# Tile 0 of the attention values computed turned, its row sums by matmuls with ones, 64 columns wide, the value bias on GpSimd, and a new order of the lists

## The edit

Tile 0's values are computed with the value rows as weights and the exponentials as moving data, so that they land turned (head dimension on partitions, four heads side by side in four column tiles). The row sums come from matmuls with a matrix of ones, 64 columns wide. The results go straight to the output projection's operand `oT` through a reciprocal and a product on VectorE, one pair for batches 0 to 2 and one for batch 3. The transposes of tile 0 and their eviction by ScalarE go. The value bias is added to the kept values by GpSimd, for all tiles. Tile 1's moves are made batch by batch, tile 2's wait for the last of tile 0's, tile 3's for the end of tile 1's values. The lists of all engines and the PSUM banks' rotation are rewritten.

```diff
@@ -58,7 +58,7 @@
         wq = sb("wq", [P, NG, H])
         vecs = sb("vecs", [P, 8, NG])
         packed = sb("packed", [P, 2 * NG * H + NG * S + H + S])
-        row_in = sb("row_in", [P, 2, H])
+        row_in = sb("row_in", [P, 3, H])
...
@@ -92,6 +92,8 @@
         resid = sb("resid", [P, NK, H])
         rinv = sb("rinv", [P, NH])
+        first_rinv = sb("first_rinv", [P, NG, P])
+        ones = sb("ones", [P, HD])
...
@@ -112,14 +114,16 @@
         flat0 = bank[0][:].rearrange("p a b -> p (a b)")
         values_v = flat0[:, 0:NH * HV].rearrange("p (h d) -> p h d", d=HV)
         u_bank = bank[1][S:P, 1, 0:P]
+        first_oT, first_sums = [bank[0][:, i].rearrange("p (g t) -> p g t", g=NG)[:, :, 0:P - TO] for i in range(2)]
+        last_oT, last_sums = [bank[1][:, 1, NG * TO * i:NG * TO * i + NG * TO].rearrange("p (g t) -> p g t", g=NG) for i in range(2)]
         turn_bank = bank[1][:, 0, :].rearrange("p (g t) -> p g t", g=NG)
         pairs = [(0, 0), (1, 0), (0, 1), (0, 2), (0, 3), (1, 1), (1, 2), (1, 3)]
-        y_bank = [unit[2 * len(pairs) % NS][:, 0, :]] + [unit[2][:, 2, :]] * (NK - 1)
+        first_y = unit[2 * len(pairs) % NS][:, 0, :]
+        y_bank = [first_y] + [unit[2][:, 2, :]] * (NK - 1)
         z_bank = unit[0][0:S, 0, 0:B]
         out_bank = [unit[1][:, 2 * i, :] for i in range(2)]
         program_bank = unit[1][:, 2, 0:B]
         mod_bank = unit[1][:, 0]
-        shift_unit = unit[2 * len(pairs) % NS][S:P, 2, 0:1]
         clock_bank = unit[2][P - HD:P, 0:2].rearrange("p a b -> p (a b)")
...
@@ -227,17 +232,18 @@
             return NG * (h % NJ) + h // NJ
-        singles = [("context", 0, 0), ("x", 0, 1), ("keys", 0, 0), ("context", 1, 1), ("queries", 0, 0), ("x", 1, 1),
-                   ("x", 2, 0), ("queries", 1, 1), ("keys", 1, 0), ("context", 2, 1), ("queries", 2, 0), ("context", 3, 1),
-                   ("x", 3, 0), ("keys", 2, 1), ("keys", 3, 1), ("queries", 3, 0), ("values", 1, 1), ("values", 2, 0),
-                   ("values", 0, 1), ("first values", 0, 0), ("values", 3, 1), ("setup", 0, 1), ("first turned", 0, 1)]
+        singles = [("context", 0, 0), ("x", 0, 1), ("keys", 0, 2), ("context", 1, 0), ("queries", 0, 3), ("x", 1, 1),
+                   ("queries", 1, 0), ("context", 2, 1), ("keys", 1, 0), ("keys", 2, 1), ("x", 2, 0), ("x", 3, 1),
+                   ("queries", 2, 0), ("queries", 3, 1), ("context", 3, 0), ("keys", 3, 0), ("values", 3, 1), ("setup", 0, 0),
+                   ("values", 0, 1), ("shift", 0, 0), ("values", 1, 0), ("values", 2, 1), ("first values", 0, 0), ("last values", 0, 1)]
         def bank_number(what, n):
             return [m for w, i, m in singles if (w, i) == (what, n)][0]
         def bank_of(what, n):
-            return bank[bank_number(what, n)]
+            m = bank_number(what, n)
+            return bank[m] if m < 2 else unit[2][:, 2 * (m - 2):2 * (m - 2) + 2]
...
@@ -248,7 +254,7 @@
         def single_read(what, n):
             return {"context": cT_done, "x": xT_done, "keys": k_done, "queries": q_done, "values": v_done,
-                    "setup": [wu_done]}[what][n]
+                    "setup": [wu_done], "shift": [bu_done], "first values": [first_scaled]}[what][n]
...
-            sp.dma_start(row_in[:], rows.unsqueeze(0).broadcast_to([P, 2, H])).then_inc(rows_in, 16)
+            sp.dma_start(row_in[:], rows.unsqueeze(0).broadcast_to([P, 3, H])).then_inc(rows_in, 16)
...
@@ -310,13 +316,20 @@
             sp.wait_ge(near_turned, 2)
             move(0, 0, 0, first_moved[0])
+            sp.wait_ge(near_turned, 2)
+            move(0, 1, 0, second_moved[0])
             sp.wait_ge(near_turned, 4)
             move(0, 0, 1, first_moved[1])
+            sp.wait_ge(near_turned, 4)
+            move(0, 1, 1, second_moved[1])
             sp.wait_ge(near_turned, 6)
             move(0, 0, 2, first_moved[2])
             sp.wait_ge(near_turned, 8)
             move(0, 0, 3, first_moved[3])
-            for q in range(1, NJ):
+            for b in range(2, B):
+                move(0, 1, b, second_moved[b])
+            sp.wait_ge(first_moved[3], 16 * NJ)
+            for q in range(2, NJ - 1):
                 move_all(0, q, near_moved[q])
             def store(k):
@@ -329,6 +342,7 @@
             sp.wait_ge(later_psum, B)
+            move_all(0, NJ - 1, near_moved[NJ - 1])
             for b in range(B):
...
@@ -371,24 +385,37 @@
                                               ALU.subtract, ALU.mult)
                 last.then_inc(done, 1)
+            def shift_values(b):
+                pool.wait_ge(rows_in, 16)
+                pool.wait_ge(v_done[b], 1)
+                kept = v_aug[:, b, :, :, 0:HD]
+                pool.tensor_tensor(kept, kept, row_in[:, 2].rearrange("p (h d) -> p h d", d=HD).unsqueeze(1).broadcast_to([P, NC, NH, HD]),
+                                   ALU.add).then_inc(v_done[b], 1)
+
+            def add_output_bias(first, last):
+                pool.wait_ge(rows_in, 16)
+                pool.wait_ge(resid_in, 16 * B)
+                pool.tensor_tensor(resid[:, first:last], resid[:, first:last],
+                                   row_in[:, 0:1].broadcast_to([P, last - first, H]), ALU.add).then_inc(resid_pre, 1)
+
             deviations(0, 2, c_moments[0], c_rstd[0])
             deviations(0, 0, x_moments[0], x_rstd[0])
             deviations(1, 2, c_moments[1], c_rstd[1])
             deviations(1, 0, x_moments[1], x_rstd[1])
-            normalise(x_in, 1, 0, x_rstd[1], x_normed[1])
-            deviations(2, 0, x_moments[2], x_rstd[2])
-            deviations(3, 2, c_moments[3], c_rstd[3])
             deviations(2, 2, c_moments[2], c_rstd[2])
             normalise(c_in, 2, 2, c_rstd[2], c_normed[2])
             deviations(3, 0, x_moments[3], x_rstd[3])
+            deviations(2, 0, x_moments[2], x_rstd[2])
+            normalise(x_in, 2, 0, x_rstd[2], x_normed[2])
+            normalise(x_in, 3, 0, x_rstd[3], x_normed[3])
+            deviations(3, 2, c_moments[3], c_rstd[3])
             normalise(c_in, 3, 2, c_rstd[3], c_normed[3])
-            normalise(x_in, 3, 0, x_rstd[3], x_normed[3])
-
-            pool.wait_ge(rows_in, 16)
-            pool.wait_ge(resid_in, 16 * B)
-            for first, last in ((0, 1), (1, NK)):
-                pool.tensor_tensor(resid[:, first:last], resid[:, first:last],
-                                   row_in[:, 0:1].broadcast_to([P, last - first, H]), ALU.add).then_inc(resid_pre, 1)
+            add_output_bias(0, 1)
+            add_output_bias(1, NK)
+            shift_values(3)
+            shift_values(0)
+            shift_values(1)
+            shift_values(2)
             def deviation2(k):
                 pool.wait_ge(stats2_done, k + 1)
...
             def keep_values(b):
                 act.wait_ge(v_psum[b], 1)
-                act.wait_ge(v_ones, 1)
+                act.wait_ge(v_ones, 2)
                 act.activation(v_aug[:, b, :, :, 0:HD], bank_of("values", b)[:].rearrange("p c (h d) -> p c h d", d=HD),
                                ACT.Identity).then_inc(v_done[b], 1)
-
-            def keep_turned_first():
-                act.wait_ge(vecs_in, 16)
-                act.wait_ge(laterT_psum, NJ)
-                for g in range(NG):
-                    last = act.activation(oT[:, g], turn_bank[:, g], ACT.Identity, bias=bv[:, g:g + 1])
-                last.then_inc(laterT_done, 1)
             def setup_input():
                 act.wait_ge(wu_psum, 1)
...
@@ -481,37 +501,35 @@
                 last.then_inc(row_exp[c][u], 1)
             context(0)
-            states(0)
             keys(0)
             context(1)
             queries(0)
             states(1)
-            states(2)
             exponentials(0, 0, 0)
             exponentials(0, 0, 1)
             context(2)
+            keys(1)
             exponentials(1, 0, 0)
-            context(3)
+            keys(2)
             exponentials(1, 0, 1)
+            states(3)
             exponentials(0, 1, 0)
             exponentials(0, 1, 1)
-            states(3)
-            keys(3)
+            context(3)
+            queries(3)
             exponentials(0, 2, 0)
             exponentials(0, 2, 1)
-            keep_values(1)
+            keep_values(3)
             exponentials(0, 3, 0)
-            keep_values(2)
             keep_values(0)
             exponentials(0, 3, 1)
             exponentials(1, 1, 0)
-            keep_values(3)
+            keep_values(1)
             exponentials(1, 1, 1)
             exponentials(1, 2, 0)
             exponentials(1, 2, 1)
-            keep_turned_first()
+            exponentials(1, 3, 0)
             exponentials(1, 3, 1)
-            exponentials(1, 3, 0)
...
@@ -527,6 +545,7 @@
             dve.memset(minus_half[:], -0.5).then_inc(consts_dve, 1)
             dve.memset(table_seed[:], 0.0).then_inc(consts_dve, 1)
             dve.memset(mean_weight[:], 1.0 / T).then_inc(consts_dve, 1)
```

(141 more changed lines are left out.)

## The computation

```python
x1 = builder_state + _mha(_layernorm(builder_state), _layernorm(base_state), W_qkv, b_qkv, W_o, b_o)   # 8 heads of 32
#   scores = q k^T / sqrt(32); attn = softmax(scores); out = attn @ v;  v = kv @ Wv.T + bv
xn = _layernorm(x1, g2, beta2)
U = (xn @ W_in.T + b_in) @ Bmat                       # [B, T, 64]
def step(s, u_t):
    s = silu(s @ A.T) + u_t
    return (s, s)
_, states = scan(step, zeros, U)                      # T = 256 steps, one after the other
return x1 + states @ Cmat + (program_probs.mean(axis=1) @ W_prog.T + b_prog)[:, None, :]
```

## Where the time went without the edit

| what | value |
|---|---|
| median of 3 runs (range) | 194.13 us (193.81 to 194.27) |
| the profiled execution: its time, span of its slowest core | 193.88 us, 192.1 us |
| busy in the span: TensorE (PE), VectorE (DVE), ScalarE (ACT), GpSimd (POOL) | 181.3, 84.2, 83.8, 32.2 us |
| the first 60.2 us: VectorE busy, ScalarE busy | 45.9, 40.2 us |
| the first 60.2 us: DVE busy by stretch | 0 to 15.2: 8.7; 15.2 to 30: 13.9; 30 to 45: 13.4; 45 to 52: 4.4; 52 to 60.2: 5.4 us |
| moves of the turned exponentials (L302, L308), median from issue to landing | 64 KB: 2.0 us; 256 KB: 5.1 us |
| granted TensorE clock | 1.00 in every stretch |

### Its profile

How to read it: one execution, slowest core, us unless ns; L and a number is a source line. 1 busy time by engine, 2 the same in 40 slices (tenths; PEclk the granted TensorE clock), 3 DMA queues, 4 the chain that set the end, 5 groups by cost and what they waited for, 6 DMA issues and landing times.

```text
span 192.1 us, 7928 instructions; the slowest of 8 cores (190.9 to 192.1 us)
## 1 busy us (share of the span) xinstructions
PE 181.3 (94%) x3556; PEld 112.5 (59%) x3556; DVE 84.2 (44%) x182; ACT 83.8 (44%) x351; POOL 32.2 (17%) x45
## 2 busy tenths in 40 slices
PE   6876988999899999999999999999999999999993
PEld 6755775778764666656656565475555555433240
DVE  2878898897682555666331231213133113110000
ACT  3344799768675323333333333333333333333331
POOL 1378995000010010220020001002002000200000
PEclk9999999999999999999999999999999999999999
DMA  5899720212799510202499920010000001001000
GB/s 134 255 321 247 154 61 3 55 30 58 153 212 206 120 44 21 61 28 60 108 200 212 201 64 3 0 30 6 3 6 28 5 3 31 0 3 30 0 8 23
DMA packets 10478, 15.30 MB, mean 80 GB/s; under 512 B 1452, under 2 KB 5196, under 8 KB 10444
## 3 DMA queue, kind: packets, MB, share of 16 engines
q1 hardware_dynamic: 10260, 14.77, 32.0%
q10 hardware_dynamic: 184, 0.02, 0.1%
HBM read 5.35 MB, written 1.05 MB: 33 GB/s over the span
## 4 chain that ended last, share of the span: by engine, by line
PE 81%; DMA 7%; DVE 4%; SPq 3%; issue 2%; ACT 1%; ACTq 0%
PE unit L982 35%; PE unit L1216 13%; PE bank L922 7%; DMA rows_sb<-in_x 5%; PE bank L995 4%; PE unit L1019 4%; PE unit L882 3%; PE bank L868 3%; PE unit L1033 2%; DMA probs_exp<-rows_sb 2%; PE bank L848 2%; PE bank L858 2%; PE bank L975 2%; DVE neg_max L562 1%; SPq L277 1%
## 5 line engine op out<-in xcount | busy, mean ns | idle before, releaser
L982 PE MATMUL unit<-packed 128*32 128x96 f32 (+3 forms) x498 | 108.3, 312 | 0.0
L520 ACT ACTIVATE yu<-unit 64x4 f32<-64x4 f32 x247 | 42.2, 171 | 82.9 <-PE unit L1216 82.9
L1216 PEld LDWEIGHTS unit<-yu,packed 128*32 128x32 f32 x992 | 35.8, 108 | 55.4 <-ACT yu L520 46.8
L1216 PE MATMUL unit<-yu,packed 128*32 128x4 f32 x992 | 57.6, 183 | 0.2 <-DVE yu L686 0.2
L982 PEld LDWEIGHTS unit<-packed 128*32 128x32 f32 x498 | 41.6, 110 | 0.0
L922 PE MATMUL bank<-v_aug,probs_exp 128*32 128x33 f32 x896 | 31.6, 202 | 0.0
L479 ACT ACTIVATE rows_sb<-unit,neg_max 128x256 f32<-128x256 f32 x64 | 24.5, 486 | 4.9 <-DVE neg_max L562 4.8
L395 POOL TENSOR_TENSOR rstd<-rstd,minus_half 128x1 f32<-128x1 f32 x8 | 4.4, 552 | 113.5 <-DVE rstd L672 87.7
L562 DVE TENSOR_REDUCE neg_max<-unit 128x4 f32<-128x1024 f32 x16 | 19.0, 1216 | 4.2 <-PE unit L882 4.1
L922 PEld LDWEIGHTS bank<-v_aug,probs_exp 128*32 128x32 f32 x896 | 19.9, 110 | 0.6 <-DMA probs_exp<-rows_sb 0.4
L572 DVE STREAM_TRANSPOSE rows_sb<-rows_sb 128x1024 f32<-128x1024 f32 x16 | 19.8, 1238 | 0.5 <-ACT rows_sb L479 0.2
(11 more groups left out here) (100 smaller groups left out, 180.6 us busy)
## 6 DMA issues: line engine op xcount, KB each, us to landing
probs_exp<-rows_sb SPq DMA_DIRECT2D x24, 256.0 KB, 5.1
probs_exp<-rows_sb SPq DMA_DIRECT2D x32, 64.0 KB, 2.0
rows_sb<-in_ctx SPq DMA_DIRECT2D x4, 256.0 KB, 6.7
rows_sb<-in_x SPq DMA_DIRECT2D x4, 256.0 KB, 7.3
resid<-in_x SPq DMA_DIRECT2D x4, 256.0 KB, 9.7
out<-out_sb SPq DMA_DIRECT2D x7, 128.0 KB
packed<-in_pack SPq DMA_DIRECT2D x1, 736.0 KB, 11.1
wkv<-in_wkvT SPq DMA_DIRECT2D x2, 256.0 KB, 7.5
```

What stands on the lines that cost most here:

```text
L520: act.activation(state(t)[0:S], z_bank, ACT.Silu).then_inc(y_ready, 1)
L982: pe.matmul(clock_bank[:, 0:columns], aT2[:, 0:HD], woT[:, 0, 0:columns], start=True, stop=True, tile_position=(0, P - HD))
L1216: z = pe.matmul(z_bank[HD * i:HD * i + HD], aT2[:, HD * i:HD * i + HD], state(t - 1), start=True, stop=True, tile_position=(0, HD * i))
```

## Forecast, written ahead of the run

Until the scan, VectorE's row maxima and turns alternating with ScalarE's exponentials were taken to bound the kernel; only the scan's start counted. Starting about 2.0 us earlier gave 194.13 - 2.0 = 192.1 us, range 190.7 to 193.8 us.

## Measured

New time over old: 1.0103, so slower.

The changed kernel takes 196.19 us (median) where the kernel before takes 193.97 us beside it: a ratio of 1.0103, 95% interval 1.0069 to 1.0137. It is slower by about 2 us, where 2 us less were forecast. One of the four executions of the changed kernel (202.38 us, two cores at a mean clock of 0.84) is left out of the ratio, since such slow executions come with the kernel before as well. The profiled execution took 196.15 us, with a span of 194.3 us on its slowest core (core 6).

The account below looks back on a forecast made before the run.

Parts of the forecast that it names:

- VectorE's first row maximum 1.4 us earlier: Front of the kernel: one set of moments and a normalisation move elsewhere, so the first maximum, at 17.66 us, comes about 1.4 us earlier.
- Less contention for the last move of tile 0, 1.5 us: Before tile 0's last values: the 3.71 us move takes 1.5 us less, as tile 1's large moves stay back.
- VectorE: about 35.3 us of work from the first maximum to tile 0's statistics in place of 33.6, and 2.5 us of idle time in place of 4.7: VectorE before the scan: with this work and idle time, tile 0's statistics start at about 54.2 us.
- The path from the last values to the projection shrinks from 2.2 to 0.7 us: Tile 0, before the projection: division, transposes and eviction shrink to about 0.7 us, counting only as the last two maxima come forward.
- The scan starts 2.0 us earlier: End of the stretch before the scan: its start, 60.31 us before, comes about 2.0 us earlier, the whole forecast gain.
- The 255 steps of the scan, which the change leaves alone: From the scan's start on: 255 steps of about half a microsecond stay unchanged, so only the scan's start counts.
- The prediction's way to a slower end: TensorE and ScalarE wait in turn, no idle time is recovered, tile 3's late moves hold a scan step: 195.0 us; slower 0.13.

## Review

### Why the prediction was wrong

**The main cause.** The change made the kernel slower because TensorE ran out of instructions. Its instructions come by DMA in packets of 16 KB, 256 instructions each, and it went on 1.24 to 1.70 us after the packet of its next block had landed. The change made one block very short and let another one's fetch meet a burst of transfers. In tile 0's values, 256 instructions were through in 1.66 us, and TensorE stood for 2.4 us (median; 1.84 to 2.67 us). In the scan, the late moves of tile 3 and those of tile 4 filled the transfers from 65 to 70 us (0.94 busy, 0.13 before), the fetch there started about 3 us after its block began, and seven of eight cores stood for 1.5 us; all the gaps of the scan sum to 2.16 us, against 0.44 us before. So the scan ended at 190.6 us on the slowest core, where it had ended at 188.4 us before. With 156 instructions of small matmuls added before the first tokens, which only move the places of the fetches, the gap in the values was gone and the kernel took 0.9918 of the time before; with 256 added, which leaves the places, it took 1.0129 of it. With tile 3's moves put back alone, it took 1.0020. These three were measured beside one another; the changed kernel's ratio of 1.0103 is from executions of its own.

**VectorE's first row maximum 1.4 us earlier, as a set of moments and a normalisation leave its list.** Right: 17.66 us before on the slowest core, 16.30 us after; in the median of the cores 17.0 and 16.0 us.

**Less contention for the last move of tile 0, 1.5 us.** Right: the move took 3.71 us before (47.38 to 51.09 us) and 2.0 us after (45.80 to 47.84 us). The same batch's values started at 47.98 us in place of 51.23 us; what is beyond the 1.7 us of the move itself is its earlier issue.

**VectorE: about 35.3 us of work from the first maximum to tile 0's statistics in place of 33.6, and 2.5 us of idle time in place of 4.7.** The work came out as forecast, 35.4 us, but the numbers for the kernel before were misread: its trace has 32.5 us busy and 6.0 us idle on the slowest core. The idle time was 3.1 us in the median of the changed kernel, and 1.6 us in the kernel without the gap in the values. VectorE's longer list was not what made the kernel slow.

**The path from the last values to the projection shrinks from 2.2 to 0.7 us.** Mis-sized. The transposes and the eviction are gone, but the reciprocal over 128x192 took 1.35 us and that over 128x64 0.56 us, where the 128x8 one before took 0.21 us. With the two products (0.36 and 0.22 us) this is 2.5 us of VectorE. In the kernel whose values had no gap (156 instructions added), VectorE ran them back to back from 49.71 us and went straight on to the last maxima at 52.09 us, so they were on the path; from the last values to the projection it took 2.4 us (49.92 to 52.31 us).

**The scan starts 2.0 us earlier.** Missed: 0.35 us in the median. Yet the step that failed is not VectorE's account. With the fetches moved out of the values, and the reciprocals as they are, the scan started at 57.98 us against 59.62 us before, 1.6 us earlier, although the added matmuls put the first maximum 0.8 us later. What failed is the unspoken assumption that TensorE issues any number of small matmuls back to back. The 2.4 us gap came within the values; VectorE waited 0.92 and 1.11 us behind it on the slowest core, whose granted clock, 1.00 until then, had a mean of 0.64 from 50 to 54 us, so that the last scores took 2.02 us (1.15 us at full clock). On core 0 the clock stayed at 1.00 through a gap of 2.67 us, and from the start of the values to the statistics it took 8.7 us (45.6 to 54.3 us), against 9.3 us on the slowest core (46.1 to 55.4 us) and 7.0 us in the median of the kernel without the gap (46.6 to 53.6 us). From the statistics to the scan's first matmul it took 4.1 us before and 4.2 us after on the slowest core, as forecast.

**The 255 steps of the scan, which the change leaves alone.** This is the costliest step of the prediction and it failed. The steps' work was the same: without gaps the scan lasts 127.4 to 127.9 us in both kernels on all but two cores. But it lasted 130.2 us (median) against 127.8 us, by the fetches that the moves held. The late moves alone, made in the kernel before, opened a gap of 0.66 to 1.34 us and cost 0.44% (0.22 to 0.65). The prediction's way to a slower end (195.0 us) did name the late moves of tile 3 holding a step of the scan, beside TensorE and ScalarE waiting for VectorE's longer list. They did hold steps, but not through data: no step of the changed kernel waited for a move, and what came late were TensorE's instructions.

The Trainium skill, "Runtime: NRT & Kernel Launch", section "Instruction fetch mechanics", says that instructions are refilled in blocks of 16 KiB (256 instructions) through a DMA queue of the sequencer's own. The trace agrees: 28 packets of 16 KB for 7308 instructions. The same section calls the cost of a block's end "mostly hidden". Here it was in most blocks, but the measurement decides, and it was not where 256 instructions lasted 1.66 us, or 3.90 us under busy transfers (gaps of 2.40 and 1.56 us).

**What stays open.** No run separates what the lower clock adds; cores of one execution only give an estimate. With the same gap of 2.40 us in the values, it took from their start to the statistics 8.4 us on two cores whose clock stayed at 1.00, and 9.0 and 9.3 us on two where it fell behind the gap. In the scan the two cores whose clock fell were some 0.9 us longer than the others, gaps aside. Against executions of the kernel before in which no core's mean clock was below 0.995, the 156 instructions gained 0.7 us (193.57 against 194.30 us), and not the full 0.8%. Nor was the rest of the scan's gaps isolated, at 97 to 109 us, where the transfers of the far half are 0.9 busy in both kernels: they come and go with the place of the blocks (0.5 to 1.3 us on one, and on core 6 another of 1.02 us), and no run moved those transfers. With the 156 instructions and tile 3's moves put back together the kernel took 0.9889 of the time before, within the interval of the instructions alone.

### What to carry to other kernels

Idle time of TensorE that is put down to "issue" and ends on the same instruction on every core is to be counted in instructions: if its distance to the next such gap is a multiple of 256, it is a late fetch, and instructions added ahead of it move it (here 156 did). Before small matmuls are packed side by side, count the instructions (four for each fp32 matmul here) and ask how long 256 of them last; a block that lasts long hides its fetch: here one of 7.85 us had no gap, one of 1.66 us had 2.40 us. Large transfers that are not urgent still cost time where TensorE is dense in instructions, since the fetch starts later behind them (2.4 to 3.2 us after the block's beginning at the gaps, 0.1 to 1.1 us with idle transfers): place them under stretches where a block lasts long.

### What the runs showed of the hardware

- A fetch of 256 instructions of TensorE started 0.1 to 1.1 us after the block began with idle transfers (the slowest core of either kernel, behind 114 us), and 2.0 to 3.6 us after it at the gaps in the scan (all cores and runs); the packet itself took 0.9 to 2.1 us at the gaps, and the next block began no sooner than 1.24 us after its end.
- Behind gaps the granted clock fell from 1.00 to the lower level for some 3.4 us on six of eight cores of the changed kernel, four of them at the gap in the values and two at the one near 70 us. In the profiled execution of the kernel before it fell on none.
- In four column tiles of 32, one batch's values and sums (24 fp32 matmuls, 48 weight loads and 48 matmuls in the trace) took 0.56 us (47.42 to 47.98 us), 5.8 ns for an instruction. That is faster than the instructions could be fetched: 256 of them were through in 1.66 us, and the packet with the next had landed 2.70 us after the block's beginning.
- VectorE's reciprocal grew with its elements: 0.21 us for 128x8, 0.56 us for 128x64, 1.35 us for 128x192, while a product of 128x192 took 0.36 us.
- GpSimd's addition of 128x512 took 1.18 to 1.19 us beside VectorE; TensorE waited for it once, 0.17 us.
